# One transfer per unit for step sizes, B and C, from re-laid scratch, with new orders of work

## What was changed

The scratch for step sizes is laid out per unit as 32 rows of 4 x 375 elements, so that each partition of `drep` is filled by one run; to lay it out so, `delta` is written by four transfers, one per 32 channels. Each of step sizes, B and C is then read by one transfer over 128 partitions in place of four over 32. The conditions on the semaphores follow. The transfer list and the orders on all engines are new; no arithmetic changes.

```diff
             def write_delta(n):
                 wait_taken(sp, ("dt", n))
-                sp.dma_start(dl_dram[:, n], delta[:, n % RING]).then_inc(dl_out[n], 16)
+                for g in range(DG):
+                    sp.dma_start(dl_dram[n, :, g], delta[ND * g:ND * g + ND, n % RING]).then_inc(dl_out[n], 16)
 
             def read_delta(n):
-                sp.wait_ge(dl_out[n], 16)
+                sp.wait_ge(dl_out[n], 16 * DG)
                 wait(sp, decay_ready, 2 * DG * (n - 2))
-                for k in range(NN):
-                    sp.dma_start(drep[ND * k:ND * k + ND, n % 2], dl_dram[:, n].rearrange("(g d) t -> d g t", g=DG))\
-                      .then_inc(d_in[n % 2], 16)
+                sp.dma_start(drep[:, n % 2], dl_dram[n].unsqueeze(0).to_broadcast([NN, ND, DG, T])).then_inc(d_in[n % 2], 16)
 
             def read_b(n):
                 sp.wait_ge(bc_out[n], 16)
                 wait(sp, drive_ready, 2 * DG * (n - 1))
-                for k in range(NN):
-                    sp.dma_start(bcrep[ND * k:ND * k + ND, n % 2, 0],
-                                 bc_dram[n, k, 0].unsqueeze(0).to_broadcast([ND, NG, T])).then_inc(b_in[n % 2], 16)
+                sp.dma_start(bcrep[:, n % 2, 0], bc_dram[n, :, 0].unsqueeze(1).to_broadcast([NN, ND, NG, T])).then_inc(b_in[n % 2], 16)
...
-    dl_dram = nc.dram_tensor("delta_scratch", (DIN, UNITS, TOKENS), F32, kind="Internal").ap()
+    dl_dram = nc.dram_tensor("delta_scratch", (UNITS, ND, DG, TOKENS), F32, kind="Internal").ap()
```

`read_c` changes as `read_b` does. The middle and the end of the transfer list, before and after:

```diff
-    ('read delta', 4), ('read b', 4), ('read c', 4), ('write bc', 5), ('write delta', 5), ('write delta', 6), ('read delta', 5),
-    ('read b', 5), ('read c', 5), ('write bc', 6), ('write delta', 7), ('read delta', 6), ('read delta', 7), ('read b', 6), ('read c', 6),
-    ('write bc', 7), ('write w', 0), ('read w', 0), ('read b', 7), ('read c', 7), ('write w', 1), ('read w', 1), ('write w', 2),
+    ('write bc', 5), ('read b', 5), ('write delta', 5), ('write delta', 6), ('read delta', 5), ('write delta', 7),
+    ('read delta', 6), ('read delta', 7), ('write bc', 6), ('read c', 5), ('read b', 6), ('write w', 0),
+    ('read c', 6), ('read w', 0), ('write bc', 7), ('read b', 7), ('read c', 7), ('write w', 1), ('read w', 1),
```

The orders beside the steps are re-sorted in the same way; for instance, for TensorE at the last steps:

```diff
-        30: [('exp', 1, 1), ('hid', 2, 7), ('logit', 2), ('hid', 2, 6), ('exp', 1, 0), ('hid', 2, 1), ('hid', 2, 3),
-            ('hid', 2, 0)],
-        31: [('exp', 1, 2), ('late',), ('sum', 7), ('trans', 2), ('hid', 2, 2), ('hid', 2, 4), ('hid', 2, 5),
+        30: [('hid', 2, 7), ('exp', 1, 0), ('logit', 2), ('hid', 2, 6), ('hid', 2, 1), ('exp', 1, 2), ('hid', 2, 3),
+            ('hid', 2, 2), ('hid', 2, 4), ('hid', 2, 5), ('late',), ('hid', 2, 0), ('sum', 7), ('trans', 2),
```

More of the change, by code:

```diff
@@ L69 @@
 BEFORE = {
-    'pe': [('warm', 521), ('warm', 533), ('warm', 352), ('warm', 312), ('mean', 0), ('warm', 513), ('gvar', 0),
+    'pe': [('warm', 521), ('warm', 533), ('warm', 352), ('warm', 312), ('mean', 0), ('gvar', 0), ('warm', 513),
         ('warm', 517), ('warm', 467), ('warm', 507), ('warm', 385), ('warm', 525), ('cen', 0), ('wdt',), ('var', 0),
-        ('warm', 529), ('warm', 531), ('mean', 1), ('warm', 344), ('gvar', 1), ('x', 0), ('x', 1), ('brep', 3),
-        ('brep', 0), ('dt', 1), ('dt', 0), ('bc', 0), ('brep', 1)],
+        ('mean', 1), ('warm', 529), ('warm', 531), ('gvar', 1), ('warm', 344), ('x', 0), ('x', 1), ('brep', 3),
+        ('dt', 1), ('dt', 0), ('bc', 0), ('brep', 0), ('brep', 1), ('brep', 2)],
     'act': [('conv', 0), ('gvar', 0), ('conv', 1), ('cen', 0), ('wdt',), ('var', 0), ('gvar', 1), ('x', 0), ('x', 1),
-        ('dt', 1), ('dt', 0), ('bc', 0), ('spread', 0), ('cen', 1), ('spread', 1), ('spread', 3), ('var', 1),
-        ('spread', 2)],
+        ('dt', 1), ('dt', 0), ('bc', 0), ('spread', 0), ('spread', 1), ('cen', 1), ('spread', 2), ('spread', 3),
+        ('var', 1)],
     'pool': [('un', 1), ('skip', 0)],
-    'dve': [('conv', 0), ('mean', 0), ('conv_w', 0), ('prelu', 0), ('conv', 1), ('mean', 1), ('un', 0), ('conv_w', 1),
-        ('prelu', 1), ('brep', 3), ('brep', 0), ('du', 0), ('brep', 1), ('brep', 2), ('du', 1)],
+    'dve': [('conv', 0), ('mean', 0), ('conv_w', 0), ('conv_w', 1), ('prelu', 0), ('conv', 1), ('mean', 1), ('un', 0),
+        ('prelu', 1), ('brep', 3), ('du', 0), ('du', 1), ('brep', 0), ('brep', 1), ('brep', 2)],
 }
@@ L82 @@
     'pe': {
[L83 to L92, removed]
@@ L93 @@
-        11: [('z', 6), ('z', 7)],
-        12: [('evar', 0), ('z', 3), ('x', 7), ('sum', 2), ('dt', 5)],
-        13: [('dt', 6), ('hid', 0, 2)],
-        14: [('hid', 0, 3)],
[L97 to L109, removed]
-        30: [('exp', 1, 1), ('hid', 2, 7), ('logit', 2), ('hid', 2, 6), ('exp', 1, 0), ('hid', 2, 1), ('hid', 2, 3),
-            ('hid', 2, 0)],
-        31: [('exp', 1, 2), ('late',), ('sum', 7), ('trans', 2), ('hid', 2, 2), ('hid', 2, 4), ('hid', 2, 5),
[L113 to L116, removed]
+        0: [('du', 0), ('spread', 0), ('spread', 1), ('spread', 2), ('cen', 1), ('du', 1), ('spread', 3)],
@@ new lines @@
+        2: [('var', 1)],
+        3: [('x', 2), ('cen', 2), ('x', 3)],
+        4: [('dt', 2), ('bc', 1), ('z', 0), ('cen', 3), ('z', 2)],
+        5: [('dt', 3), ('var', 2), ('sum', 0), ('wo',)],
+        6: [('var', 3), ('z', 1), ('x', 5)],
+        8: [('x', 4), ('z', 5), ('dt', 4), ('z', 3), ('sum', 1)],
+        9: [('bc', 2)],
+        10: [('out', 0), ('z', 4), ('z', 7)],
+        11: [('x', 6), ('z', 6), ('evar', 0), ('x', 7)],
+        12: [('sum', 2)],
+        13: [('dt', 5), ('dt', 6)],
@@ new lines @@
+        14: [('hid', 0, 3)],
+        15: [('hid', 0, 2), ('logit', 0)],
+        16: [('hid', 0, 0), ('hid', 0, 1)],
+        17: [('sum', 3), ('bc', 3), ('dt', 7)],
+        18: [('hid', 0, 5)],
+        20: [('out', 1), ('sum', 4), ('evar', 1)],
+        22: [('hid', 0, 4), ('hid', 1, 5), ('hid', 0, 7)],
+        23: [('exp', 0, 2), ('hid', 0, 6), ('trans', 0)],
+        24: [('exp', 0, 0), ('exp', 0, 1)],
+        25: [('logit', 1), ('sum', 5)],
+        26: [('exp', 0, 3), ('hid', 1, 4), ('hid', 1, 3), ('hid', 1, 0), ('out', 2), ('hid', 1, 2)],
@@ new lines @@
+        27: [('hid', 1, 7)],
+        28: [('hid', 1, 1)],
+        29: [('hid', 1, 6), ('trans', 1), ('evar', 2), ('base', 0), ('sum', 6), ('exp', 1, 1), ('exp', 1, 3)],
+        30: [('hid', 2, 7), ('exp', 1, 0), ('logit', 2), ('hid', 2, 6), ('hid', 2, 1), ('exp', 1, 2), ('hid', 2, 3),
+            ('hid', 2, 2), ('hid', 2, 4), ('hid', 2, 5), ('late',), ('hid', 2, 0), ('sum', 7), ('trans', 2),
+            ('out', 3), ('base', 1), ('evar', 3), ('exp', 2, 1), ('exp', 2, 0), ('exp', 2, 2), ('logit', 3),
+            ('hid', 3, 3), ('hid', 3, 0), ('hid', 3, 4), ('hid', 3, 5), ('hid', 3, 1), ('hid', 3, 2), ('exp', 2, 3),
+            ('exp', 3, 2), ('trans', 3), ('base', 2), ('spr', 3, 2), ('spr', 3, 0), ('spr', 3, 1), ('exp', 3, 0),
+            ('exp', 3, 1), ('hid', 3, 6), ('hid', 3, 7), ('spr', 3, 3), ('exp', 3, 3), ('base', 3)],
@@ L117 @@
     },
     'act': {
-        3: [('x', 2), ('x', 3), ('dt', 2), ('bc', 1), ('cen', 2), ('z', 2), ('z', 0), ('dt', 3), ('cen', 3),
-            ('var', 2)],
+        3: [('x', 2), ('x', 3), ('cen', 2), ('dt', 2), ('bc', 1), ('z', 0), ('cen', 3), ('z', 2), ('var', 2),
+            ('dt', 3)],
         5: [('wo',)],
-        6: [('var', 3), ('z', 1), ('x', 5), ('x', 4), ('z', 5), ('dt', 4)],
-        8: [('out', 0), ('x', 6), ('z', 4), ('bc', 2), ('z', 6), ('z', 3), ('z', 7), ('evar', 0)],
-        10: [('x', 7), ('dt', 6), ('dt', 5)],
+        6: [('var', 3), ('z', 1), ('x', 4), ('z', 5), ('x', 5), ('dt', 4)],
@@ L125 @@
+        8: [('z', 3), ('bc', 2), ('out', 0), ('z', 7), ('z', 4), ('z', 6), ('x', 6), ('evar', 0)],
+        10: [('x', 7), ('dt', 5), ('dt', 6)],
         11: [('hid', 0, 2), ('hid', 0, 3)],
-        12: [('hid', 0, 0), ('hid', 0, 1)],
-        16: [('exps', 0), ('dt', 7), ('bc', 3)],
-        19: [('out', 1), ('hid', 0, 5)],
+        12: [('hid', 0, 1), ('hid', 0, 0)],
+        16: [('dt', 7), ('exps', 0), ('bc', 3)],
+        19: [('hid', 0, 5), ('out', 1)],
         20: [('evar', 1)],
-        21: [('hid', 0, 4), ('exp', 0, 2), ('hid', 0, 7), ('hid', 0, 6), ('hid', 1, 5), ('trans', 0)],
+        21: [('hid', 0, 7), ('hid', 0, 4), ('hid', 1, 5), ('hid', 0, 6), ('trans', 0), ('exp', 0, 2)],
@@ L131 @@
         23: [('exp', 0, 0)],
         25: [('exp', 0, 1)],
[L133 to L142, removed]
+        26: [('exp', 0, 3), ('exps', 1), ('hid', 1, 3), ('hid', 1, 4)],
@@ new lines @@
+        27: [('hid', 1, 0), ('out', 2), ('hid', 1, 1), ('hid', 1, 2), ('hid', 1, 7), ('hid', 1, 6), ('trans', 1),
+            ('evar', 2), ('result', 0), ('exp', 1, 1), ('exp', 1, 3), ('hid', 2, 7), ('exp', 1, 0), ('hid', 2, 6),
+            ('hid', 2, 1), ('exp', 1, 2), ('hid', 2, 3), ('hid', 2, 2), ('hid', 2, 4), ('hid', 2, 5), ('exps', 2),
+            ('trans', 2), ('hid', 2, 0), ('out', 3), ('evar', 3), ('result', 1), ('exps', 3), ('hid', 3, 4),
```

(45 more changed lines are left out.)

## The program it belongs to

```python
dbl = x @ xproj_w.T
dt, Bm, Cm = dbl[..., :16], dbl[..., 16:32], dbl[..., 32:]
delta = softplus(dt @ dt_w.T + dt_b)              # step sizes, 128 channels
def step(h, inp):                                 # h: 128 channels x 16 states
    u_t, dt_t, B_t, C_t = inp
    h = exp(dt_t[:, :, None] * A) * h + (dt_t * u_t)[:, :, None] * B_t[:, None, :]
    return h, einsum('bdn,bn->bd', h, C_t)
...
h = h + (fwd + bwd) * 0.5
h = h + experts(layernorm(h))                     # top 2 of 8, each 64 -> 128 -> 64
```

## Where the time went without the edit

| | |
|---|---|
| measured time, median of 3 (range) | 230.12 us (228.02 to 234.31) |
| the profiled execution's own time | 230.26 us |
| its span on the slowest core | 228.4 us (cores 223.5 to 228.4) |
| busy: TensorE, VectorE, ScalarE, GpSimd | 180.7, 192.4, 170.2, 133.1 us |
| transfers | 24.70 MB, mean 108 GB/s, 47.0% of 16 DMA engines on the main queue |
| VectorE drive products (L1082), scans (L1098) | 64 x 925 ns, 64 x 1691 ns |
| GpSimd states by C (L1183) | 105.8 us in 32 |

### Its profile

How to read it: one execution, slowest core, us unless ns; L and a number is a source line. 1 busy time by engine, 2 the same in 40 slices (tenths; PEclk the granted TensorE clock), 3 DMA queues, 4 the chain that set the end, 5 groups by cost and what they waited for, 6 DMA issues and landing times.

```text
span 228.4 us, 2858 instructions; the slowest of 8 cores (223.5 to 228.4 us)
## 1 busy us (share of the span) xinstructions
PE 180.7 (79%) x778; PEld 88.0 (39%) x778; DVE 192.4 (84%) x262; ACT 170.2 (75%) x289; POOL 133.1 (58%) x66
## 2 busy tenths in 40 slices
PE   6499984679958897876663772999489999989994
PEld 3456331323434353333221321353145534445643
DVE  3675399999999999999999999999999989405461
ACT  3125799999699964999999996289996638565550
POOL 1000002994599977977756643998889988750000
PEclk9755999599988999998895898599956999999998
DMA  5970089705959805965651679108910060050000
GB/s 126 237 191 0 35 133 237 189 0 114 236 141 219 186 0 127 235 162 123 149 136 39 138 162 230 23 2 154 224 28 1 2 135 1 5 138 30 0 20 17
DMA packets 13673, 24.70 MB, mean 108 GB/s; under 512 B 2926, under 2 KB 11098, under 8 KB 13658
## 3 DMA queue, kind: packets, MB, share of 16 engines
q1 hardware_dynamic: 13514, 24.48, 47.0%
q10 hardware_dynamic: 144, 0.03, 0.1%
HBM read 22.36 MB, written 2.15 MB: 107 GB/s over the span
## 4 chain that ended last, share of the span: by engine, by line
issue 37%; PE 31%; ACT 12%; DVE 10%; POOL 8%; POOLq 0%; DVEq 0%; ACTq 0%
PE ps_job L588 21%; PE ps_du L588 7%; POOL states L1183 7%; ACT dec L916 6%; DVE ps_b L1082 6%; DVE states L1098 3%; PE ps_b L588 3%; ACT L775 2%; ACT x_or_prod L781 1%; ACT sz L781 1%; DVE yz L1109 1%; POOL skip L1169 1%; ACT hidden L781 0%; POOL du L1175 0%; ACT weight_t L884 0%
## 5 line engine op out<-in xcount | busy, mean ns | idle before, releaser
L1183 POOL TENSOR_TENSOR states<-states,bcrep 128x1500 f32<-128x1500 f32 (+1 forms) x32 | 105.8, 3320 | 18.6 <-DVE states L1098 17.2
L1098 DVE TENSOR_TENSOR_SCAN states<-dec,ps_b 128x750 f32<-128x750 f32 x64 | 106.3, 1691 | 0.0
L916 ACT ACTIVATE dec<-drep,decay 128x374 f32<-128x374 f32 x112 | 57.3, 595 | 1.8 <-DMA drep<-delta_scratch 1.7
L1082 DVE TENSOR_TENSOR ps_b<-ps_du,bcrep 128x750 f32<-128x750 f32 x64 | 57.1, 925 | 0.8 <-issue 0.5
L775 ACT ACT_TABLE_LOAD x36 | 46.2, 1283 | 1.3 <-PEq L1202 0.7
L588 PE MATMUL ps_du<-du,w_sel_d 128*128 128x375 f32 x64 | 29.3, 550 | 16.2 <-DVE ps_b L1082 13.7
L588 PE MATMUL ps_job<-eun,w_w 128*128 128x375 f32 x52 | 23.3, 566 | 6.7 <-ACT hidden L781 5.4
L1155 POOL TENSOR_TENSOR un<-cen,sq 128x377 f32<-128x377 f32 x3 | 2.9, 981 | 38.2 <-ACT sq L821 38.2
L588 PE MATMUL ps_job<-states,w_sum_n 128*32 128x375 f32 x256 | 21.9, 482 | 2.5 <-POOL states L1183 2.3
L588 PEld LDWEIGHTS ps_du<-du,w_sel_d 128*128 128x128 f32 x64 | 11.5, 203 | 29.2 <-issue 18.2
L588 PEld LDWEIGHTS ps_job<-eun,w_w 128*128 128x128 f32 x52 | 10.7, 222 | 17.6 <-ACT hidden L781 6.9
(11 more groups left out here) (134 smaller groups left out, 228.8 us busy)
## 6 DMA issues: line engine op xcount, KB each, us to landing
bcrep<-bc_scratch SPq DMA_DIRECT2D x60, 187.5 KB, 6.3
drep<-delta_scratch SPq DMA_DIRECT2D x28, 187.5 KB, 4.5
spread_w<-weight_scratch SPq DMA_DIRECT2D x6, 375.0 KB, 5.6
delta_scratch<-delta SPq DMA_DIRECT2D x7, 187.5 KB, 2.3
x_or_prod<-in_x SPq DMA_DIRECT2D x4, 187.5 KB, 4.3
w_w<-in_w SPq DMA_DIRECT2D x1, 512.0 KB, 5.6
bc_scratch<-bc SPq DMA_DIRECT2D x8, 46.9 KB, 2.2
out<-result SPq DMA_DIRECT2D x4, 93.8 KB
```

What stands on the lines that cost most here:

```text
L916: ins = act.activation(dec[:, step % DEC_SLOTS, k * T + 1:k * T + T], drep[:, n % 2, g, seg(r)], ACT.Exp, scale=decay[:, 1, at:at + 1])
L1082: v.tensor_tensor(ps_b[:, part].rearrange("p (a b) -> p a b", b=T), ps_du[:, step % 2, 0:T].unsqueeze(1).to_broadcast([P, NG // 2, T]), bc ...
L1098: v.tensor_tensor_scan(states[:, step % ST_SLOTS].rearrange(flat)[:, part][:, order], dec[:, step % DEC_SLOTS, r + i * half:r + i * half + ...
L1183: g.tensor_tensor(states[:, step % ST_SLOTS, part], states[:, step % ST_SLOTS, part], bcrep[:, n % 2, 1, part], ALU.mult)\
```

## Timing with the edit

New time over old: 1.3212, so slower.

The changed kernel takes 302.16 us (median of 4, 301.74 to 305.48), beside 229.86 us for the kernel before on the same chip. It is 72.3 us slower, on every core (spans 288.3 to 303.7 us), and the ratio of the means is 1.3212, with a 95% interval of 1.3096 to 1.3329. The prediction was 229.6 us.

A forecast was written before the change was run, and what follows sets the result against it. The prediction took VectorE to bound the kernel from its first drive product to its last, with reads costing 0 us; 230.1 + 0.5 (late C) - 1 (new orders) = 229.6 us, range 225.0 to 234.5.

The forecast's parts named there:

- VectorE sets the pace between its first and its last drive product: VectorE, 100 to 190 us: busy for all of 50 us, then 38.96 of 40, waiting for no transfer; saved reads cannot shorten it.
- one large read takes about 8 us: Merged reads of B, C and step sizes: one large read should take about 8 us, as four small ones together took.
- term of 0 us for all the reads: Reads of B, C and step sizes, 88 transfers made 22: all off VectorE's path, so 0 us.
- The way to a slower kernel: One large read lands in 12 us or more, GpSimd begins unit 6 8 us late: 235 us; slower by over 2%: 0.13.
- the new orders bring about -1 us: Orders before the scans and in the tail, shuffled without work removed: about -1 us, give or take 2.
- C of unit 6 behind the weight write costs 0 to +1 us: GpSimd's unit 6: C, queued behind the expert-weight write, comes 3 to 4 us late, mostly absorbed by idle time: 0 to +1 us.

## Review

### Why the prediction was wrong

**The main cause.** The changed kernel took 302.2 us where 229.6 were forecast. The change gave each read of step sizes, B and C a source pattern whose first dimension is 4 (4 states by 32 channels, or 4 repeats of 32 rows), and such a read kept only 4 of the core's 16 DMA engines busy. Their mean busy share stood at 0.25 while reads were in flight, at 66 to 104 GB/s, where the kernel before had 0.96 and 226 GB/s at the same place, and VectorE idled 49.3 us for B and 16.3 us for decays that waited for step sizes. With these reads alone put back to four transfers, each with 32 first, the changed kernel took 233.5 us in place of 302.2. With one large transfer kept but the rows ordered so that 32 comes first, it took 232.2 us. With the reads cut in two, each with 2 first, the share was 0.13 and the time 450.9 us. And the kernel before, with the repeats of its B and C reads written as 4 x 8 and nothing else changed, dropped to a share of 0.25 and rose from 229.6 to 243.8 us (one run each for the last two). Neither size, nor count, nor the orders by themselves do that.

The Trainium skill (DMA: Bandwidth & Descriptors, section "Rules for kernel authors") has a rule for it: the number of engines is set by the slowest dimension of the access patterns, and "a leading zero-stride broadcast of c copies — confines the whole DMA to at most c engines". By that rule the reads get 4 engines, 2 when cut in two and 16 with 32 first; the traces agree, with shares of 0.25, 0.13 and 0.94 to 1.04.

**That VectorE sets the pace between its first and its last drive product, so that reads are off its path.** Right for the kernel before. It held only as long as transfers arrived in time, which the prediction took for granted.

**That one large read takes about 8 us, as the four together did.** This is the step that failed. The prediction scaled by bytes and took it that a merged transfer uses the same engines; a read of step sizes took 14.7 us even where no other read was issued for the first 8 us of it, and 20.7 us in company. From it came the wrong term of 0 us for all the reads. Three reads of 750 KB per unit are 2.3 MB, which four engines at some 105 GB/s move in 22 us, while VectorE needs about 21 us for a unit's drive products and scans. So the reads had no slack left, but their rate alone would cost only about 1 us per unit (an estimate from these figures). The rest is transfers that wait for one another: short writes landed late (25.0 us for 46.9 KB, where the median is 2.2), and the reads of their data could be issued only then. From 125 to 179 us the chain that ended last is a write of B and C (25.0 us), a write of step sizes (11.0 us) and their read (15.1 us), almost without a gap. Over the whole span transfers are 43% of that chain; in the kernel before none stands on it.

**The way to a slower kernel.** The prediction named the true mechanism, that fewer engines share one large read, but priced it at 235 us as one late arrival of C (12 us to landing, GpSimd 8 us late once), and gave a slowdown of over 2% a chance of 0.13. The loss recurs through the scans, with waits for all three kinds of read (49.3 us of VectorE for B, 44.2 us of GpSimd for C, 54.2 us of ScalarE for step sizes; they overlap), so the size was off by a factor of 14 (72.3 us in place of 5). The pattern in the diff already showed the leading 4.

**That the new orders bring about -1 us, and that C of unit 6 behind the weight write costs 0 to +1 us.** With the reads in four again and all else new, the kernel was 0.3 to 3.6% slower than before, and 0.3 to 1.8% slower with the interleaved rows, which also load 128 KB more. So the gain of 1 us did not come: the orders, the new transfer list and the step sizes written in four together seem to cost a little. Which of them does was not tried. The lateness of C was forecast well: with the reads in four again, GpSimd began unit 6 at 159.96 us after 2.45 us of waiting for it, where 160 and 3 to 4 us late were forecast. The chain that ended last did not run through this wait, so it cost nothing. With one large read on interleaved rows it did not wait for C at all.

**What stays open.** The new list puts the read of B of unit 5 between two writes that stood together before, and that read waits until the first has landed. How much of the 72.3 us needs this order together with the slow reads is not known, since the merged reads were not run with the old list. With the old list and only B and C on four engines, 14.2 us were lost.

### What to carry to other kernels

Before merging transfers, look at the first dimension of the source pattern: here it went with the share of the DMA engines that worked (0.25 for 4, 0.13 for 2, about 1 for 32), and a repeat or a block of 4 in front left three quarters of them idle. Where the data wants such a block first, reorder the rows so that a large dimension leads, as 32 did here, or keep several transfers. The destination side was not varied by itself. In a profile the sign is a DMA share that stands at a flat 1/4 or 1/8 while transfers are queued, and small writes on the same queue that land late. And ask not only whether the rate suffices, but which transfers wait for each other's landing.

### What the runs showed of the hardware that was not expected

- One engine moves far more than the kernel before let it: 104 GB/s on four engines and 53 on two are 26 GB/s each, whereas before sixteen gave 226 to 251 (14 to 16 each). The reads to 32 partitions with the 4 by 8 pattern, at 105 GB/s on four engines, reach 26 each too. The interleaved rows, with a share of 0.94, moved 388 GB/s between 38 and 42 us, with 750 KB landing in 4.7 to 6.5 us, and the main queue's share over the span fell from 47.0% to 36.2% for nearly the same bytes. Whether the spread over partitions or the order of repeats does that was not separated, and the time did not gain by it, as no wait of VectorE ended with a transfer there.
- On four engines a read with no other near it ran at 66 GB/s (69 to 73 us), and several queued ones at 104, at the same share of 0.25. A busy share alone does not give the rate.
- Writes issued behind reads on a few engines land late: one of B and C took 25.0 us, and in the kernel before with the 4 by 8 pattern the seven writes of step sizes had a median of 12.4 us (2.3 without it). With the reads in two, the writes of B and C had a median of 15.6 us.
